# Corner weighting on VectorE instead of GpSimd, and sample weighting and column sum in two halves each

### Which function is being tuned?

```python
q_feat = bilinear_sample(feature_map, ref[:, :, None, :])[:, :, 0]     # corner values x corner weights
queries = q_feat @ W_q.T
h = gelu(layer_norm(q_feat @ W_o1 + b_o1, ln_g, ln_b))
off = (h @ W_o2 + b_o2).reshape(B, Nq, NHEAD, 2) * OFFSET_SCALE
sampled = bilinear_sample(feature_map, ref[:, :, None, :] + off * scale)  # 8 points, 4 corners each
keys, values = sampled @ W_k.T, sampled @ W_v.T
attn = softmax(scores(queries, keys) / sqrt(dh))
h = concatenate([attn @ values, txt], axis=1)
h = h + lds_mixer(layernorm(h))
h = h + experts_top2(layernorm(h))
```

### What was edited?

The multiplication of the corner values moves from GpSimd to VectorE, as four pieces of 128 x 512, for the batch two ahead of the current one, in the last slot of a batch (the first two batches before the loop). The weighting of samples (L1098) and the column sum (L1110) become two instructions each, one for points 0 to 3 and one for 4 to 7. The first half of the weighting stands ahead of the score shift, where before the whole stood behind it. The second half of the sum stands behind `attend_sum`. TensorE waits for each half of the sum by itself; GpSimd waits for both. The remaining hunks only pass the flag `nxt2` (there is a batch two ahead) through the bodies.

```diff
@@ -115,6 +115,9 @@
 
 
 OFFSET_STEPS = 33
+CORNER_STEPS = 4
+SHARES = 2
+SUM_SHARES = 2
 NORM_STEPS = 26
 ROUTE_STEPS = 19
 
...
@@ -401,23 +404,12 @@
             nc.gpsimd.memset(x2n[:], 0.0).then_inc(cleared, 1)
             nc.gpsimd.memset(batch_row[:], 0.0).then_inc(cleared, 1)
 
-            def weight_corners(b):
-                pool.wait_ge(qc_in, 16 * (b + 1))
-                nc.gpsimd.tensor_tensor(qc[:], qc[:], corner_w[:], ALU.mult).then_inc(qc_weighted, 1)
-
-            def start():
-                pool.wait_ge(sampling_consts_in, 16 * len(SAMPLING_CONSTS))
-                weight_corners(0)
-
-            def body(b, par, nxt):
-                if nxt:
-                    weight_corners(b + 1)
-
+            def body(b, par, nxt, nxt2):
                 pool.wait_ge(idx_ready, b + 1)
                 for t in range(TILES):
 
                     if due((b - 1) * TILES + t + 1):
-                        pool.wait_ge(g_summed, (b - 1) * TILES + t + 1)
+                        pool.wait_ge(g_summed, SUM_SHARES * ((b - 1) * TILES + t + 1))
                     pool.sem_inc(pool_passed, 1)
                     for k in range(POINTS):
                         nc.gpsimd.indirect_dma_start(
...
@@ -436,7 +428,7 @@
             def queries(b, half):
 
                 if half == 0:
-                    pe.wait_ge(qc_weighted, b + 1)
+                    pe.wait_ge(qc_weighted, CORNER_STEPS * (b + 1))
                     if due(b):
                         pe.wait_ge(pix_ready, b)
                     if due((b - 2) * CHUNKS):
...
@@ -462,8 +454,8 @@
 
             def turn_samples(n, t):
 
-                pe.wait_ge(g_summed, n + 1)
                 for half in range(2):
+                    pe.wait_ge(g_summed, SUM_SHARES * n + half + 1)
                     if due(2 * (n - 1) + half + 1):
                         pe.wait_ge(t_moved, 2 * (n - 1) + half + 1)
                     for j in range(4):
...
@@ -1090,24 +1082,36 @@
                 assert step.n == OFFSET_STEPS
                 yield
 
-            def weight_samples(n, b, par, t):
-                dve.wait_ge(gather_in[t], GATHER * (b + 1))
-                dve.wait_ge(offset_step, (b + 1) * OFFSET_STEPS)
-                at = 4 * SCALED[t]
-                view = G[:, t, :].rearrange("p (k c) -> p k c", c=CH)[:, at:, :]
-                V.tensor_tensor(view, view, w4[par][:, t, at:].unsqueeze(2).to_broadcast([P, 4 * POINTS - at, CH]),
+            def weight_corners(b):
+
+                dve.wait_ge(qc_in, 16 * (b + 1))
+                for half in range(2):
+                    for x in range(2):
+                        at = slice(half * QUERIES // 2, (half + 1) * QUERIES // 2)
+                        V.tensor_tensor(qc[:, x, at], qc[:, x, at], corner_w[:, x, at], ALU.mult).then_inc(qc_weighted, 1)
+                        yield
+
+            def weight_samples(n, b, par, t, share):
+                if share == 0:
+                    dve.wait_ge(gather_in[t], GATHER * (b + 1))
+                    dve.wait_ge(offset_step, (b + 1) * OFFSET_STEPS)
+                first = SCALED[t] if share == 0 else POINTS // 2
+                at, to = 4 * first, 2 * POINTS * (share + 1)
+                view = G[:, t, :].rearrange("p (k c) -> p k c", c=CH)[:, at:to, :]
+                V.tensor_tensor(view, view, w4[par][:, t, at:to].unsqueeze(2).to_broadcast([P, to - at, CH]),
                                 ALU.mult).then_inc(g_weighted, 1)
 
-            def sum_samples(n, b, t):
-
-                dve.wait_ge(g_weighted, n + 1)
-                if SCALED[t]:
-
-                    dve.wait_ge(g_scaled, b * sum(k > 0 for k in SCALED) + sum(k > 0 for k in SCALED[:t + 1]))
-                if due(2 * (n - 1)):
-                    dve.wait_ge(t_full, 2 * (n - 1))
-                view = G[:, t, :].rearrange("p (k x c) -> p k x c", x=2, c=2 * CH)
-                V.tensor_tensor(g2[t % 2][:], view[:, :, 0, :], view[:, :, 1, :], ALU.add).then_inc(g_summed, 1)
+            def sum_samples(n, b, t, share):
+
+                dve.wait_ge(g_weighted, SHARES * n + share + 1)
+                if share == 0:
+                    if SCALED[t]:
+                        dve.wait_ge(g_scaled, b * sum(k > 0 for k in SCALED) + sum(k > 0 for k in SCALED[:t + 1]))
+                    if due(2 * (n - 1)):
+                        dve.wait_ge(t_full, 2 * (n - 1))
+                half = slice(share * POINTS // 2, (share + 1) * POINTS // 2)
+                view = G[:, t, :].rearrange("p (k x c) -> p k x c", x=2, c=2 * CH)[:, half]
+                V.tensor_tensor(g2[t % 2][:, half], view[:, :, 0, :], view[:, :, 1, :], ALU.add).then_inc(g_summed, 1)
 
             def scores_of(n, b, par, t):
                 dve.wait_ge(kv_full, 2 * n + 2)
...
@@ -1375,7 +1379,7 @@
                      [],
                      [norm1_stats(b, par, (3, 4, 5))] * S,
                      [run(add_mixed(s, 1 - par, 1), norm2_stats(s, 1 - par, chunk(1)))] * M + [finish(f, par, 0)] * E),
-                    ([],
+                    ([weight_corners(b + 2)] * nxt2,
                      [],
                      [norm1_stats(b, par, (6,))] * S,
                      [run(add_mixed(s, 1 - par, 2), norm2_stats(s, 1 - par, chunk(2)))] * M),
...
@@ -1393,17 +1397,33 @@
                     left = [c for c in left if next(c, c) is not c]
 
             def start():
+                drain([weight_corners(0)])
                 drain([offset_norm(0, 0)])
                 drain([offset_gelu(0)])
                 drain([positions(0, 0)])
-                weight_samples(0, 0, 0, 0)
-                sum_samples(0, 0, 0)
-                weight_samples(1, 0, 0, 1)
-                sum_samples(1, 0, 1)
+                drain([weight_corners(1)])
+                for t in range(2):
+                    for share in range(SHARES):
+                        weight_samples(t, 0, 0, t, share)
+                    for share in range(SUM_SHARES):
+                        sum_samples(t, 0, t, share)
                 dve.wait_ge(consts_in, 16 * len(CONSTS))
 
-            def body(b, par, nxt):
-                slots = slot_chains(b, par, nxt)
+            def body(b, par, nxt, nxt2):
+                slots = slot_chains(b, par, nxt, nxt2)
+
+                def weigh(n, t, share):
+                    if t < TILES - 2:
+                        weight_samples(n + 2, b, par, t + 2, share)
+                    elif nxt:
+                        weight_samples(n + 2, b + 1, 1 - par, t + 2 - TILES, share)
+
+                def add_up(n, t, share):
+                    if t < TILES - 2:
+                        sum_samples(n + 2, b, t + 2, share)
+                    elif nxt:
+                        sum_samples(n + 2, b + 1, t + 2 - TILES, share)
+
                 for t in range(TILES):
                     n = TILES * b + t
                     chains, mid, late, last = slots[t]
...
@@ -1412,23 +1432,19 @@
                     scores_sum(n)
                     fill(chains, 2)
                     scores_max(n)
+                    weigh(n, t, 0)
                     chains = chains + mid
                     fill(chains, 2)
                     scores_shift(n)
-                    if t < TILES - 2:
-                        weight_samples(n + 2, b, par, t + 2)
-                    elif nxt:
-                        weight_samples(n + 2, b + 1, 1 - par, t + 2 - TILES)
+                    weigh(n, t, 1)
                     chains = chains + late
                     fill(chains, 1)
                     attend(n)
                     chains = chains + last
-                    if t < TILES - 2:
-                        sum_samples(n + 2, b, t + 2)
-                    elif nxt:
-                        sum_samples(n + 2, b + 1, t + 2 - TILES)
+                    add_up(n, t, 0)
                     fill(chains)
                     attend_sum(n)
+                    add_up(n, t, 1)
                     fill(chains)
                     attend_recip(n)
                     fill(chains)
```

More of the change, by code:

```diff
@@ L329, in schedule @@
             for b in range(4):
-                body(b, b % 2, True)
+                body(b, b % 2, True, True)
             with eng.Fori(0, (BATCH - 6) // 2) as i:
[L333 to L336, removed]
+                body(2 * i + 4, 0, True, True)
+                body(2 * i + 5, 1, True, True)
+            body(BATCH - 2, 0, True, False)
+            body(BATCH - 1, 1, False, False)
             tail()
@@ L426, in body @@
                         ).then_inc(gather_in[t], 16)
-            schedule(pool, start, body, lambda: None)
+            schedule(pool, lambda: None, body, lambda: None)
         @block.tensor
@@ L1338, in some, with slot_chains @@
                     yield
-            def slot_chains(b, par, nxt):
+            def slot_chains(b, par, nxt, nxt2):
                 M, E, R = active("mixer", b), active("experts", b), active("rest", b)
@@ L1398, in start, with body @@
```

(15 more changed lines are left out.)

### What did one profiled run look like?

How to read it: one execution, slowest core, us unless ns; L and a number is a source line. 1 busy time by engine, 2 the same in 40 slices (tenths; PEclk the granted TensorE clock), 3 DMA queues, 4 the chain that set the end, 5 groups by cost and what they waited for, 6 DMA issues and landing times.

```text
span 1778.6 us, 28736 instructions
## 1 busy us (share of the span) xinstructions
PE 1399.7 (79%) x8672; PEld 1116.0 (63%) x8672; DVE 1389.3 (78%) x3746; ACT 715.5 (40%) x1937; POOL 1274.9 (72%) x1052
## 2 busy tenths in 40 slices
PE   1343676888888888888887888887878888889897
PEld 1343565766767676766766676665757676767574
DVE  4376878879798888979798888979698898987422
ACT  0212224353453525353453535353353535353532
POOL 4788887877787788877777788877777787874000
PEclk9966778999999999999899999999899999999999
DMA  3332323233333423233332423333332323231000
GB/s 113 106 105 80 113 81 114 82 96 103 97 106 91 122 81 112 84 98 101 100 100 86 123 79 100 96 100 100 99 107 81 120 81 102 84 100 52 5 5 9
DMA packets 75336, 160.71 MB, mean 90 GB/s; under 512 B 38688, under 2 KB 40224, under 8 KB 72992
## 3 DMA queue, kind: packets, MB, share of 16 engines
q0 software_dynamic: 49152, 134.28, 25.6%
q1 hardware_dynamic: 26016, 24.39, 4.5%
HBM read 154.09 MB, written 4.51 MB: 89 GB/s over the span
## 4 chain that ended last, share of the span: by engine, by line
POOL 53%; issue 20%; PE 14%; DVE 9%; ACT 2%; DMA 1%; DVEq 0%; POOLq 0%; SPq 0%; ACTq 0%
POOL G L423 52%; DVE g L1110 2%; PE pA L449 2%; PE ring L606 2%; PE ring L585 2%; PE ring L581 2%; PE ring L594 2%; POOL qc L406 2%; PE kv L481 1%; DMA G<-in_fm_rows,idx 1%; PE pA L536 1%; DVE av L1140 1%; DVE states L1211 1%; ACT G L775 1%; PE ring L608 1%
## 5 line engine op out<-in xcount | busy, mean ns | idle before, releaser
L423 POOL DMA_INDIRECT G<-in_fm_rows,idx x1024 | 1195.2, 1167 | 330.3 <-issue 308.5
L481 PE MATMUL kv<-wkv,sT 128*128 128x128 f32 x2048 | 295.4, 304 | 174.2 <-DVE prodv L1133 166.0
L481 PEld LDWEIGHTS kv<-wkv,sT 128*128 128x128 f32 x2048 | 272.9, 214 | 211.2 <-DVE prodv L1133 123.8
L1098 DVE TENSOR_TENSOR G<-G,w 128x1536 f32<-128x1536 f32 (+1 forms) x128 | 250.2, 1955 | 84.9 <-DMA G<-in_fm_rows,idx 84.7
L775 ACT ACTIVATE G<-G,w 128x64 f32<-128x64 f32 x640 | 161.5, 335 | 348.4 <-DMA G<-in_fm_rows,idx 343.9
L829 ACT ACTIVATE a<-ring,b 128x384 f32<-128x384 f32 x288 | 163.9, 579 | 155.8 <-PE ring L585 100.3
L581 PE MATMUL ring<-X,w 128*128 128x384 f32 x288 | 132.8, 562 | 76.0 <-ACT a L829 43.2
L1110 DVE TENSOR_TENSOR g<-G 128x1024 f32<-128x1024 f32 x128 | 172.6, 1348 | 0.7 <-ACT G L775 0.7
L766 ACT ACTIVATE sT<-tbank 128x512 f32<-128x512 f32 x256 | 136.7, 584 | 62.5 <-PE tbank L470 62.4
L470 PE MATMUL tbank<-ident,g 128*128 128x128 f32 x1024 | 139.0, 281 | 21.0 <-DVE g L1110 21.0
L470 PEld LDWEIGHTS tbank<-ident,g 128*128 128x128 f32 x1024 | 123.3, 148 | 35.2 <-DVE g L1110 21.9
(11 more groups left out here) (134 smaller groups left out, 2210.3 us busy)
## 6 DMA issues: line engine op xcount, KB each, us to landing
qc<-in_qcorn SPq DMA_DIRECT2D x16, 1024.0 KB, 5.0
G<-in_fm_rows,idx POOLq DMA_INDIRECT x1024
out<-fin SPq DMA_DIRECT2D x32, 96.0 KB, 2.2
corner_w<-in_wtab SPq DMA_DIRECT2D x1, 1024.0 KB, 6.9
out<-fin SPq DMA_DIRECT2D x16, 64.0 KB
w<-in_w_in SPq DMA_DIRECT2D x2, 192.0 KB, 2.5
H<-in_txt SPq DMA_DIRECT2D x16, 19.2 KB
out<-fin SPq DMA_DIRECT2D x16, 19.2 KB
```

The costliest lines, as they stand in the source:

```text
L423: nc.gpsimd.indirect_dma_start(out=G[:, t, k * 4 * CH:(k + 1) * 4 * CH], out_offset=None, in_=fm_rows, in_offset=bass.IndirectOffsetOnAxis ...
L481: mm = nc.tensor.matmul(kv[:, k, :], sT[t % 2][:, k, :], wkv[:], start=True, stop=True)
L1098: V.tensor_tensor(view, view, w4[par][:, t, at:].unsqueeze(2).to_broadcast([P, 4 * POINTS - at, CH]), ALU.mult).then_inc(g_weighted, 1)
```

### How long did it take before?

| | us |
|---|---|
| time, median of 3 runs (lowest to highest) | 1776.95 (1775.62 to 1779.73) |
| span of the profiled execution | 1778.6 |
| PE busy, share | 1399.7, 79% |
| DVE (VectorE) busy | 1389.3, 78% |
| POOL (GpSimd) busy | 1274.9, 72% |
| ACT (ScalarE) busy | 715.5, 40% |
| L1098, weighting of samples, DVE, 128 of them | 250.2, 1.955 each |
| L1110, column sum, DVE, 128 of them | 172.6, 1.348 each |
| L406, corner weighting, POOL, 16 of them | 72.4 |
| POOL waiting for the indices of L1078 | 21.5, 6 times |
| DVE in front of L1098, waiting for gathers | 84.7 |

### What did the forecast say?

GpSimd's gathers were taken to bound the kernel at 98.9 us a batch; afterwards, with VectorE and TensorE waiting on each other, 93 us. Saving 5.8 us over sixteen batches gives 92 us: 1685 us predicted, range 1645 to 1725.

### Did it help?

The kernel now needs 5.4% less time.

The kernel takes 1684.24 us (median of 4 runs, 1671.19 to 1689.22) against 1778.34 us (1775.62 to 1783.21) before, measured together: a ratio of 0.9457, 95% interval 0.9418 to 0.9496. The profiled execution has a span of 1681.3 us, against 1778.6.

A forecast was written before the change was run, and what follows sets the result against it.

The forecast's parts named there:

- GpSimd sets the pace: GpSimd's gather stream: 98.9 us a batch, of which 64 gathers with issue take 93.9 and the corner weighting 4.54.
- The wait of 2.16 us for late indices: GpSimd after the corner weighting: VectorE's add lasts 5.45 us, indices come late; the change takes off some of this wait.
- Corner weighting off GpSimd, the stalls of VectorE gone: Batch end: 4.54 us leave GpSimd's path; VectorE loses a 4.2 us stretch, gains pieces and starts, stays at 84 us.
- A gather waits until the VectorE operation that it meets has ended, so halves hold it for less: Gathers beside VectorE's weighting: 14 us excess a batch; halves of 0.9 and 0.65 us give 4 to 5 us back.
- The corner pieces hold more than estimated: Four new corner pieces on VectorE: estimated to lose 1 us a batch of what the halves give back to gathers.
- VectorE and TensorE don't follow all the way: GpSimd alone would need about 90 us a batch; VectorE's 84 us and waits with TensorE put it at 93.
- The way to a slower end: First weighting half stalls VectorE in each of 128 tiles; 0.9 us more than given back means 1800 us; slower 0.05.

### Why was the prediction right, and where its sum was off?

The main cause of the measured outcome is that GpSimd set the pace of the kernel and it and VectorE held each other up: gathers waited for the end of VectorE operations with two SBUF inputs, and VectorE stood still under the corner weighting. The change shortened the first and ended the second, and the kernel went from 1778.34 to 1684.24 us. The time that all 1024 gathers take beyond 0.946 us each (their loss, below) fell from 226 to 127 us. Moving the corner weighting alone gave 47.9 us. Halving the sample weighting and the column sum alone, in the new order of the slot, gave 68.4. Both together gave 94 of the 116 that these add up to, and 110 when the halves stood at the old places of the whole instructions (1668.65 us). So a part of what is missing is the price of the new order. Another is that the path has moved: over ten batches of the full loop, the chain that ended last ran on average over 46 of a batch's 64 gathers before and over 22 after the change, and what is saved on the others no longer shortens it. How much belongs to each is not shown, as halves alone in the old order were not measured.

**GpSimd sets the pace: right.** The prediction took a batch as 64 gathers of 1.467 us with their issue, plus the corner weighting. With the corner weighting alone moved, the whole saving is accounted for by GpSimd's own stream: 4.0 us a batch of corner weighting, less 1.3 of slower gathers and waits, and 5.8 us of an earlier start. The wait of 2.16 us for late indices, which the prediction read in one batch, was not one of every batch: in the loop GpSimd waited five times before, 14 us in all.

**Corner weighting off GpSimd, the stalls of VectorE gone: right.** All 16 corner weightings on GpSimd hold one VectorE operation until they end (a nine-element multiply took 4.88 us). VectorE's busy time for a batch of the full loop fell from 86.3 to 84.1 us although it took over the corner pieces. The prediction said 84, and met it by luck: it started from 84.4, the busy time of a 98 us window, where a full batch of 100.4 us had 86.3, and it expected a net fall of 0.5 us where 2.2 were measured. The two errors cancel.

**A gather waits until the VectorE operation that it meets has ended, so halves hold it for less: right in the mechanism, and too small in size.** The prediction put 4 to 5 us a batch on it and took off 1 for the corner pieces. Measured, the gathers' loss at weighting and sum fell from 224 to 91 us, 8.3 us a batch, and the corner pieces took 1.9. With the small rest, the net is 6.2 us where 3 to 4 were assumed, and GpSimd alone would need 87.7 us a batch (64 x 1.370), not 90. The two halves placed directly behind each other gave the same relief, with a loss of 115 us instead of 127 over the kernel; whole instructions in the same places, with the corner weighting moved too, had 239 and took 62 us longer. So it is the length of one instruction that counts and not the spread over the slot.

**The corner pieces hold more than estimated.** They run close to the first half of the weighting, the score shift and the second half, and 12 gathers were held from a piece through to the end of a weighting half. This stretch of the changed kernel's timelines shows it (VectorE, then GpSimd):

```profile
894.40 0.68 DVE L1091 TENSOR_TENSOR qc<-qc,corner_w 128x512 f32<-128x512 f32 x1
895.00 0.21 DVE L1132 TENSOR_TENSOR shifted<-scores,smax 128x64 f32<-128x64 f32 x1
895.14 1.22 DVE L1101 TENSOR_TENSOR G<-G,w 128x1024 f32<-128x1024 f32 x1
...
894.83 2.35 POOL L415 DMA_INDIRECT G<-in_fm_rows,idx  x1 [0.30 <-issue]
```

The gather started in the corner piece and ended at 897.18, 0.8 us after the weighting half (896.36): three operations with two SBUF inputs, without a gap, held it as one. With the halves of the weighting behind the score shift, the loss at the pieces is 6 us over the whole kernel instead of 30, but that at the weighting halves is 72 instead of 50, so little is gained in sum. In the changed kernel the gathers held by the pieces lie on the chain that ended last: with the pieces left out altogether the five gathers of such a stretch took 5.73 instead of 7.88 us.

**VectorE and TensorE don't follow all the way: right that something else holds the batch, but the term that fixed the total was a guess.** The prediction put the batch at 93 us, VectorE's 84 us busy plus waits for which it had no row, and it measured 93.2. That is in part luck, for 93 is a mean of two kinds of batch: the first ones, without all later stages, take 88 us, the full ones 95, of which VectorE is idle for 11. GpSimd waits 5.4 us a batch for indices ((115.0 - 28.0) / 16), so its rate no longer sets the time. But no single engine does. The chain that ended last goes round once a batch, from the indices over the first 22 or 23 gathers, their landing and the other engines to the next indices; of 95.1 us, GpSimd has 25.1, VectorE 19.6 and TensorE 19.0 in it. With the corner weighting left out on every engine the time fell by 36 us, about the pieces' own 37, which looks like VectorE's limit; on the chain, though, VectorE's share stayed and GpSimd's fell by 2.2 us of the 2.7 that a batch lost. By that reading, which no run tests by itself, the pieces cost mainly through the gathers that they hold.

**What the sum left out.** The start gave 5.8 us more. Before, the second corner weighting in the prologue ran just as VectorE prepared the first indices, and held its add until it ended. From VectorE's timeline before:

```profile
29.40 0.29 DVE L1021 TENSOR_TENSOR o<-o,lng 128x128 f32<-128x128 f32 x1
29.72 4.63 DVE L1024 TENSOR_TENSOR o<-o,lnb 128x128 f32<-128x128 f32 x1
34.39 0.29 DVE L1027 TENSOR_TENSOR o<-o 128x128 f32<-128x128 f32 x1
```

Two neighbours of the same shape take 0.29 us each, and the one between them 4.63: 4.3 us. Most of the rest is that the first corner weighting is done at 13.4 us on VectorE and was done at 14.8 on GpSimd. So 91 us in the batches and 5.8 in front of them make up the difference of the spans, 97 us; the medians differ by 94.

**The way to a slower end,** a stall in each tile because the first weighting half waits for its gathers ahead of the score shift, didn't happen: VectorE waits 41.5 us for gathers in front of the weighting, against 84.7 before. (The figure of 1800 us for that way is 1685 plus 128 x 0.9 us, so it counts 0.9 us in each tile on top of the forecast, and not on top of what the change gives back.) But the order has a price. With both halves behind the score shift the kernel took 1668.65 us, 16 less than the change. The gathers' loss is 12 us smaller there (115 against 127), but a batch of the full loop takes nearly the same time (94.7 against 95.1 us), so where the rest of the 16 us comes from stays open.

### What carries over to other kernels?

Where GpSimd issues indirect gathers and sets the pace, compare the median and mean of one gather, and look at what VectorE runs when a slow one starts. If it is an elementwise operation with both inputs in SBUF, cut it in two: here 256 more instructions and no less work brought 68 us, and 62 us where the order stayed the same and only the instructions were cut. Put no elementwise work on GpSimd between gathers either: it takes its own time there and stops VectorE as well. Two cures for one bottleneck need not add up: ask how much of the relieved work is still on the chain that ended last once the first cure is in. And when leaving work out saves just the time that the work took, look at the chain before calling its engine the limit, for the work may have cost by holding another engine up.

### What did the runs show of the hardware that was not expected?

A `tensor_scalar` of nine elements was held for 4.9 us by GpSimd's tensor operation, so in that direction not only operations with two inputs wait. The Trainium skill (SBUF — State Buffer, "Who interferes with whom") counts `tensor_scalar` among the operations that can take the pair of ports that VectorE shares with GpSimd, when their operands meet its conditions; by that rule, the trace agrees.

A held gather that met the first of two back-to-back halves is let go between them in most cases (149 of 175), but not in all (26); what decides it is not known from these runs.

The four runs of the changed kernel spread over 1%, in the order of TensorE's mean granted clock: 1671.19 us at 0.957, 1683.14 at 0.948, 1685.35 at 0.946, 1689.22 at 0.932. Four runs don't show whether the clock is the cause.
